# A spectral convolution kernel: weight transfers of the middle phase in 1 KB pieces on two queues, mode transfers on GpSimd's queue

**Profiler page.** One profiled execution on the slowest core, in us unless ns is written; L12 is line 12 of the kernel. 1 busy time (PEld: TensorE's weight loads), 2 busy tenths in 40 slices (PEclk: granted clock), 3 DMA queues, 4 the chain that ended last, 5 costly groups with the idle time before them and its releaser, 6 DMA issues.

```text
span 3210.4 us, 80894 instructions
## 1 busy us (share of the span) xinstructions
PE 2633.3 (82%) x29611; PEld 2213.8 (69%) x29611; DVE 2513.4 (78%) x3800; ACT 1759.5 (55%) x2339; POOL 1055.7 (33%) x821
## 2 busy tenths in 40 slices
PE   5999994223248997899799889979988997999999
PEld 2434442222237896898789779968977896898998
DVE  5777773222248998899799889979997997999998
ACT  4676671000036566566556656655665565666665
POOL 2343440000003442343344244424424442443444
PEclk9999997666668999999899999999999998999999
DMA  9999979999944664565556466555646565565665
GB/s 280 332 336 292 311 224 225 216 218 217 217 94 113 141 148 104 128 152 114 132 129 140 98 148 138 131 120 130 145 95 145 134 149 120 113 147 110 137 142 130
DMA packets 1222497, 529.15 MB, mean 165 GB/s; under 512 B 540120, under 2 KB 1211864, under 8 KB 1218136
## 3 DMA queue, kind: packets, MB, share of 16 engines
q1 hardware_dynamic: 1210420, 479.35, 64.4%
q10 hardware_dynamic: 10628, 37.75, 4.3%
q0 software_dynamic: 1184, 8.39, 0.7%
HBM read 370.25 MB, written 155.19 MB: 164 GB/s over the span
## 4 chain that ended last, share of the span: by engine, by line
PE 34%; DVE 17%; issue 13%; DMA 4%; ACT 1%; POOL 1%; DVEq 1%; SPq 0%; POOLq 0%; ACTq 0%
PE ps L840 24%; PE ps L814 4%; PE ps L808 4%; DMA b_xt<-x 4%; DVE b_th L1161 3%; DVE b_zl L1197 3%; DVE b_ob L1215 2%; DVE b_ob L1210 2%; DVE b_ob L1211 2%; POOL b_vb L1307 1%; DVE b_vb L1192 1%; DVE b_vb L1193 1%; ACT b_zh L969 1%; PE ps L790 0%; DVE b_xm L1067 0%
## 5 line engine op out<-in xcount | busy, mean ns | idle before, releaser
L1307 POOL TENSOR_TENSOR b_vb<-b_yb 128x512 f32<-128x512 f32 x512 | 542.4, 1077 | 1622.7 <-ACT b_yb L962 1534.3
L1197 DVE SCALAR_TENSOR_TENSOR b_zl<-b_vb,b_sc,b_zh 128x1024 f16<-128x1024 f32 x512 | 657.1, 1314 | 109.1 <-ACT b_zh L969 107.6
L840 PE MATMUL ps<-b_wh,b_zh 128*128 128x192 f16 (+2 forms) x6080 | 632.8, 241 | 35.2 <-DVE b_ob L1215 30.8
L969 ACT ACTIVATE b_zh<-b_vb,b_sc 128x1024 f16<-128x1024 f32 x512 | 569.7, 1142 | 140.1 <-DVE b_vb L1193 125.3
L840 PE MATMUL ps<-b_wh,b_zl 128*128 128x192 f16 (+2 forms) x6080 | 625.7, 240 | 0.0
L840 PE MATMUL ps<-b_wl,b_zh 128*128 128x192 f16 (+2 forms) x6080 | 624.4, 239 | 0.0
L840 PEld LDWEIGHTS ps<-b_wh,b_zh 128*128 128x128 f16 x6080 | 497.5, 99 | 110.7 <-DVE b_ob L1215 40.1
L962 ACT ACTIVATE b_yb<-ps 128x512 f32<-128x512 f32 x512 | 303.4, 597 | 430.9 <-PE ps L814 428.0
L840 PEld LDWEIGHTS ps<-b_wh,b_zl 128*128 128x128 f16 x6080 | 500.2, 99 | 25.3
L840 PEld LDWEIGHTS ps<-b_wl,b_zh 128*128 128x128 f16 x6080 | 499.1, 99 | 25.0
L808 PE MATMUL ps<-cst,b_xt 128*128 128x128 f32 x2048 | 328.3, 284 | 116.3 <-DMA b_xt<-x 60.5
(11 more groups left out here) (162 smaller groups left out, 3277.9 us busy)
## 6 DMA issues: line engine op xcount, KB each, us to landing
room<-x SPq DMA_DIRECT2D x256, 512.0 KB, 5.7
b_xt<-x SPq DMA_DIRECT2D x256, 512.0 KB, 6.8
out<-b_ob SPq DMA_DIRECT2D x256, 512.0 KB
b_om<-modes_o ACTq DMA_DIRECT2D x32, 512.0 KB, 10.0
modes_o<-m_o ACTq DMA_DIRECT2D x64, 192.0 KB
modes_x<-a_xc POOLq DMA_DIRECT2D x8, 1024.0 KB, 5.9
room<-L_conv_w_pos_r SPq DMA_DIRECT2D x4, 2048.0 KB, 21.9
room<-L_conv_w_pos_i SPq DMA_DIRECT2D x4, 2048.0 KB, 28.1
```

Of the source, the lines that this page charges most:

```text
L840: last = nc.tensor.matmul(ps[:, CV + i, (row + q0) * C:(row + q1) * C], z[:, pair % RING, part, :], w[:, part, q0:q1, :].rearrange("p q o ...
L969: nc.scalar.activation(z_slot(zh, n), v_slot(n), ACT.Copy, scale=col["rstd"]).then_inc(z_hi, 1)
L1197: v.scalar_tensor_tensor(z_slot(zl, n), v_slot(n), col["rstd"], z_slot(zh, n), ALU.mult, ALU.subtract).then_inc(z_lo, 1)
L1307: nc.gpsimd.tensor_tensor(vb[:, n % 4, :, 0:2, :], cols[:, :, :, 0:PH], cols[:, :, :, 1:1 + PH], ALU.subtract)\
```

**Old kernel.**

| | us |
|---|---|
| time, median of 3 runs | 3203.94 |
| lowest, highest | 3200.68, 3210.15 |
| the profiled execution, own time | 3212.13 |
| its span in the trace | 3210.4 |

**Task.**

```python
u_ft = jnp.fft.rfft2(u, axes=(1, 2))
w_pos = jax.lax.complex(w_pos_r, w_pos_i)          # each (64, 64, 32, 32): i, o, kx, ky
w_neg = jax.lax.complex(w_neg_r, w_neg_i)
top = einsum('bxyi,ioxy->bxyo', u_ft[:, :M1, :M2, :], w_pos)
bot = einsum('bxyi,ioxy->bxyo', u_ft[:, h - M1:, :M2, :], w_neg)
...
x = x + _L0_conv_ref(_gn(x), L0_conv_w_pos_r, L0_conv_w_pos_i, L0_conv_w_neg_r, L0_conv_w_neg_i)
x = x + _L1_conv_ref(_gn(x), L1_conv_kernels, 0)
```

**Patch.** A weight buffer now holds 8 kx: one row of it is 1 KB, and a pair of chunks shares it. There are two such buffers (`room` and `m_w`) in the place of four of half the size, so that the space is the same. Real parts are issued by SyncE, imaginary parts by ScalarE; the first imaginary part is issued by ScalarE behind its last copies of phase A, the next real part when phase M begins. A later real part waits until both chunks of the pair before the last have been multiplied; an imaginary part stands in ScalarE's program behind its copies of those chunks. GpSimd issues the mode loads (each once VectorE has read the buffer) and the stores. The loops of ScalarE and GpSimd are unrolled. What is computed, and each engine's operations on data, stay as they were.

```diff
--- before.py
+++ after.py
@@ -209,9 +209,9 @@
             nc.vector.tensor_copy(w_sq[:, :], ps[:, 2, 0:1])
 
 
-def weight_chunks(w_pair):
-
-    return [w.rearrange("i o (m k) y -> m i o (k y)", k=KC) for w in w_pair]
+def weight_pairs(w_pair):
+
+    return [w.rearrange("i o (m k) y -> m i o (k y)", k=2 * KC) for w in w_pair]
 
 
 def phase_a(nc, x, w_pos, modes_x, ps, con, con_in, ident, ones, mean0, dev0, room, w_first):
@@ -283,11 +283,8 @@
 
             sync.wait_ge(dft_done, NCH)
             sync.wait_ge(sq_done, NCH)
-            first = room[:, :].rearrange("p (u o m) -> p u o m", u=2, o=C)
-            w_v = weight_chunks(w_pos)
-            for u in range(2):
-                for ri in range(2):
-                    sync.dma_start(first[C * ri:C * ri + C, u, :, :], w_v[ri][u]).then_inc(w_first[u], 16)
+            first = room[:, :].rearrange("p (o m) -> p o m", o=C)
+            sync.dma_start(first[0:C, :, :], weight_pairs(w_pos)[0][0]).then_inc(w_first[0], 16)
 
         @block.tensor
         def _(pe):
@@ -400,6 +397,11 @@
                 image(b)
             for q in range(NKB):
                 take_modes(B - 1, q)
+
+            act.wait_ge(dft_done, NCH)
+            act.wait_ge(sq_done, NCH)
+            first = room[:, :].rearrange("p (o m) -> p o m", o=C)
+            act.dma_start(first[C:P, :, :], weight_pairs(w_pos)[1][0]).then_inc(w_first[0], 16)
 
         @block.vector
         def _(dve):
@@ -516,63 +518,42 @@
     with ExitStack() as ctx:
         sb = lambda name, shape, dt=F32: ctx.enter_context(nc.sbuf_tensor(name, shape, dt))
         sem = lambda name: ctx.enter_context(nc.semaphore(name))
-        wt_first = room[:, :].rearrange("p (u o m) -> p u o m", u=2, o=C)
-        wt_rest = sb("m_w", [P, NW - 2, C, MC])
-        wt = lambda u: wt_first[:, u] if u < 2 else wt_rest[:, u - 2]
+        wt_rest = sb("m_w", [P, C, 2 * MC])
+        wt = [room[:, :].rearrange("p (o m) -> p o m", o=C), wt_rest[:, :, :]]
         xs = sb("m_x", [P, 2, B, MC])
         st = sb("m_s", [P, 2, MC, 4 * B])
         ot = sb("m_o", [P, 2, KC, KT * C])
         seed = sb("m_seed", [1, 2, 8])
         rstd = sb("m_rstd", [P, 6, B])
-        w_in = w_first + [sem(f"w_in{u}") for u in range(2, NW)]
+        w_in = w_first
         xs_in = [sem(f"xs_in{u}") for u in range(2)]
         s_ready, o_done, o_evac, norm_step = sem("s_ready"), sem("o_done"), sem("o_evac"), sem("norm_step")
         var_ready, sqrt_done = sem("m_var_ready"), sem("m_sqrt_done")
         o_stored = [sem(f"o_stored{u}") for u in range(2)]
         block = ctx.enter_context(nc.Block())
         xs_v = modes_x.rearrange("b p (m e) -> m p b e", e=MC)
-        w_v = [weight_chunks(pair) for pair in (w_pos, w_neg)]
+        w_v = [weight_pairs(pair) for pair in (w_pos, w_neg)]
         o_v = modes_o.rearrange("q b (m k) (t e) -> m t (q b) k e", k=KC, t=TQ)
-        HALF = NM // 2
+        NJ = NM // 2
+        HALF = NJ // 2
+
+        def part_of(j, ri):
+            return wt[j % 2][C * ri:C * ri + C, :, :], w_v[j // HALF][ri][j % HALF]
 
         @block.sync
         def _(sync):
-            def load_w(sign, m_half, u):
-                for ri in range(2):
-                    sync.dma_start(wt(u)[C * ri:C * ri + C, :, :], w_v[sign][ri][m_half]).then_inc(w_in[u], 16)
-
-            def load_x(m, u):
-                sync.dma_start(xs[:, u, :, :], xs_v[m]).then_inc(xs_in[u], 16)
-
-            def multiplied(n):
-
-                sync.wait_ge(o_done, n * KC + (KC + GIVEN))
-
-            for u in range(NW):
-                if u < 2:
-                    load_x(u, u)
-                else:
-                    load_w(0, u, u)
-            for u in range(NW):
-                multiplied(u + 1)
-                load_x(u + 2, u % 2)
-                load_w(0, u + NW, u)
-
-            with sync.Fori(1, HALF // NW + 1) as t:
-                for u in range(NW):
-                    multiplied(t * NW + (u + 1))
-                    load_x(t * NW + (u + 2), u % 2)
-                    load_w(1, (t - 1) * NW + u, u)
-            for u in range(2):
-                multiplied(NM - NW + u + 1)
-                load_x(NM - NW + u + 2, u % 2)
+            for j in range(1, NJ):
+                if j >= 2:
+                    sync.wait_ge(o_done, (2 * j - 3) * KC + (2 * KC + GIVEN))
+                sync.dma_start(*part_of(j, 0)).then_inc(w_in[j % 2], 16)
 
         @block.tensor
         def _(pe):
             with pe.Fori(0, NM // NW) as t:
                 for w in range(NW):
                     u = w % 2
-                    pe.wait_ge(w_in[w], t * 32 + 32)
+                    if w % 2 == 0:
+                        pe.wait_ge(w_in[w // 2], t * 32 + 32)
                     pe.wait_ge(s_ready, t * NW + (w + 1))
                     for k in range(KC):
                         pe.wait_ge(o_evac, t * (NW * KC) + (KC * w + k + 1))
@@ -580,7 +561,7 @@
                             for tq in range(TQ):
                                 mode = k * NKY + tq * KT + i
                                 last = nc.tensor.matmul(ps[32 * tq:32 * tq + 32, KC * u + k, C * i:C * i + C],
-                                                        st[:, u, mode, :], wt(w)[:, :, mode], start=True, stop=True)
+                                                        st[:, u, mode, :], wt[w // 2][:, :, MC * u + mode], start=True, stop=True)
                         last.then_inc(o_done, 1)
 
         @block.vector
@@ -616,21 +597,40 @@
 
         @block.scalar
         def _(act):
-            for u in range(2):
-                act.dma_start(seed[:, u, :], con_in).then_inc(o_stored[u], 16)
+            act.dma_start(*part_of(1, 1)).then_inc(w_in[1], 16)
             act.wait_ge(var_ready, 1)
             nc.scalar.activation(rstd[:, 4, :], rstd[:, 3, :], ACT.Sqrt).then_inc(sqrt_done, 1)
-            with act.Fori(0, NM // 2) as t:
-                for u in range(2):
-                    act.wait_ge(o_stored[u], t * 64 + 16)
-                    for k in range(KC):
-                        act.wait_ge(o_done, t * (2 * KC) + (KC * u + k + 1 + KC) + GIVEN)
-                        nc.scalar.activation(ot[:, u, k, :], ps[:, KC * u + k, :], ACT.Copy).then_inc(o_evac, 1)
-                    act.wait_ge(o_evac, t * (2 * KC) + (KC * u + KC + 8))
-                    for tq in range(TQ):
-                        act.dma_start(o_v[t * 2 + u, tq], ot[32 * tq:32 * tq + 3 * B, u, :, :]).then_inc(o_stored[u], 16)
+            for n in range(NM):
+                u = n % 2
+                act.wait_ge(o_stored[u], n // 2 * 64 + 16)
+                for k in range(KC):
+                    act.wait_ge(o_done, KC * n + (k + 1 + KC) + GIVEN)
+                    nc.scalar.activation(ot[:, u, k, :], ps[:, KC * u + k, :], ACT.Copy).then_inc(o_evac, 1)
+                if u == 1 and n // 2 + 2 < NJ:
+                    act.dma_start(*part_of(n // 2 + 2, 1)).then_inc(w_in[n // 2 % 2], 16)
+
+        @block.gpsimd
+        def _(pool):
+            def load_x(n):
+                pool.dma_start(xs[:, n % 2, :, :], xs_v[n]).then_inc(xs_in[n % 2], 16)
+
+            def store(n):
+                u = n % 2
+                pool.wait_ge(o_evac, KC * n + (KC + 8))
+                for tq in range(TQ):
+                    pool.dma_start(o_v[n, tq], ot[32 * tq:32 * tq + 3 * B, u, :, :]).then_inc(o_stored[u], 16)
+
             for u in range(2):
-                act.wait_ge(o_stored[u], NM // 2 * 64 + 16)
+                load_x(u)
+            for u in range(2):
+                pool.dma_start(seed[:, u, :], con_in).then_inc(o_stored[u], 16)
+            for n in range(NM):
+                if n + 2 < NM:
+                    pool.wait_ge(s_ready, n + 1)
+                    load_x(n + 2)
+                store(n)
+            for u in range(2):
+                pool.wait_ge(o_stored[u], NM // 2 * 64 + 16)
 
 
 def phase_b(nc, x, out, modes_x, modes_o, ps, con, con_in, ident, ones, halves, taps, w_sq, mean0, dev0, fi_hi, fi_lo):
```

**Outcome.** The kernel now needs 4.0% less time.

| | before | after |
|---|---|---|
| median, us | 3206.33 | 3079.4 |
| lowest, highest, us | 3200.68, 3210.15 | 3074.24, 3083.19 |
| ratio, 95% interval | | 0.9604 [0.9583, 0.9626] |
| span of the profiled execution, us | 3210.4 | 3081.3 |
| phase M begins (first weight or mode load of its own), us | 525.1 | 524.0 |

The change saves 126.9 us (3206.33 - 3079.4). The traces put all of it in phase M, which takes 258.2 us where it took 389.9 (131.7 us less); phase B takes 2299.2 us where it took 2295.4, a difference of 0.2%.

A forecast was written before the change was run, and what follows sets the result against it. Phase M was taken as bound by weight transfers in 512-byte rows: 408 us at 216 GB/s becoming 315 at 280 gives 93 us, less 12 at the ends, about 80. 3204 - 80 = 3124 us, 8 in 10 between 3085 and 3170.

The forecast's parts named there:

- the phase was bound by its transfers: Phase M, 600 to 680 us: TensorE busy 22.9 of 80 us, DMA share 1.17 at only 216 GB/s.
- the 512-byte rows, 4 KB apart in DRAM, were the limit: Phase M: weight rows, 67.1 of 88.1 MB, limit; half as many packets, twice as long, on two queues should come faster.
- The rate of 280 GB/s: Phase M's estimated new rate, between 216 and phase A's 337 GB/s: 315 us for 88.1 MB, giving 93 us back.
- The sum: Phase M: 88.1 MB take 408 us at 216 GB/s, 315 at 280; 93 us back less 12, about 80.
- The costs at the ends: Phase M: 5 us idle DMA from a late first imaginary part; 7 us more for two chunks behind the last byte.
- The mode loads: Phase M: their wait behind weights, 18.5 us to landing, is removed; no separate gain in the sum.
- The way to end slower: Phase M: GpSimd's mode-row descriptors or ScalarE held in a 4 MB issue limit at 28 us per chunk, not 25; about 3250 us.

**Why the prediction was right in its direction and wrong in its size.**

**The cause of the gain: weights now fill both halves of the partitions at once.** A weight part, real or imaginary, fills 64 of the 128 partitions. On one queue the parts came one after the other, and such a stream moved some 205 GB/s whether its pieces were 512 bytes (the kernel before) or 1 KB (the kernel after with all later weights on SyncE's queue: 3194.4 us, so 115 us of the 127 gained are lost). With real parts on one queue and imaginary parts on another, both halves fill together: 385 GB/s in even stretches, 359 as the mean of 80 us inside the phase, and 3079.4 us. That it is the half, and not the queue, two runs show: two queues that fill the same half at a time took 3174.2 us with stretches at 205 GB/s, and one queue whose parts were spread over all 128 partitions took 3077.4 us with stretches near 385 (its weights lie in the wrong places, its transfers are of the same bytes). What in the path to 64 partitions gives the 205 GB/s, the engines or the memory's ports, no run here separates. The Trainium skill, "SBUF — State Buffer", section "Door 1: The DMA port swizzle", says that partitions 0 to 63 are reached through 8 of 16 ports and puts the limit near 218 GB/s against 436 for all 128. The 205 GB/s here agree. The same page, section "Can I just issue two DMAs to hit both halves?", says no, with 6% measured. Here the measurement differs: the second queue raised the mean of the same 80 us from 246 GB/s (1 KB, one queue) to 359.

**That the phase was bound by its transfers: right.** TensorE worked 22.9 of 80 us, the DMA engines had a share of 1.17, and when the weights came faster the phase shrank from 389.9 to 258.2 us.

**That the 512-byte rows, 4 KB apart in DRAM, were the limit: wrong.** This is the step that failed. The prediction took the length of the pieces for the limit, and named the two queues only in passing; it never asked which partitions a transfer fills. With 512-byte pieces put back and the two queues kept the kernel took 3107.5 us: the length is worth 28 us, and only beside the other half, where it lifts even stretches from 348 to 385 GB/s. With all later weights on one queue, the 1 KB pieces and GpSimd's queue together gained 12 us (3194.4), less than GpSimd's queue alone (3180.0). That the time fell as far as forecast, and further, was luck: the same change also brought the second queue, and with it the other half.

**The rate of 280 GB/s, with phase A's 337 as the ceiling: too low, and this put the time outside the range.** No mechanism stood behind the 280, only its place between two measured rates. The phase ran at 31.4 us for a pair of chunks (11.0 MB, so 351 GB/s), where two chunks had taken 50.9. The estimate of 280 gave 3124 us, the low end of the range, 3085 us, stood for some 320 GB/s, and 3079.4 was measured. Phase A's 337 GB/s was no ceiling of the engines, since even stretches of phase M now run at 385; TensorE was busy for 74.8 of 80 us there, but why phase A stays below 385 was not tested. That phase M averages 351 and not 385 goes at least in part with the two buffers: SyncE waited 187.9 us for TensorE to free one, and between 622 and 626.4 us the rate fell to 245 GB/s. The sum was also too large in its base: it spread 88.1 MB over the phase, though the first 8.4 MB of weights are issued at the end of phase A in both kernels. Counted from the first product to the start of the last two chunks, the 14 chunks between took 353.0 us before (537.5 to 890.5) and 213.2 after (541.6 to 754.9), 139.8 less, where the sum gives 157 (408 - 251) for the measured 351 GB/s; with the two ends below, 132.9 are left, and the beginning of phase B moved by as much (915.0 to 782.1).

**The costs at the ends, 5 us at the start and 7 at the end: near at the start, but by another path, and too high at the end.** The prediction took 5 us of idle DMA for a first imaginary part that starts late. The engines stood idle for 10 us (499 to 509 us: 0 GB/s, where 208 were moved before), yet no product waited for that part. The first product came 4.1 us later (541.6 against 537.5) because VectorE waited 5.5 us for the first mode load, which it had not done before. At the end 27.3 us lay between the start of the last two chunks and phase B, where 24.5 did: 2.8 us more, since the kernel before also had two chunks left there.

**The mode loads: a gain that the sum did not hold.** The prediction said that their wait behind the weights goes, and priced it at nothing. Moving mode loads and stores alone to GpSimd made the kernel before 26 us faster (3180.0 us, 239 GB/s as the mean of the same 80 us where it was 216), and putting them back made the new one 35 us slower (3114.3 us). The 249 us that VectorE waited for modes in the kernel before were mostly the weights' time in disguise: with modes early, TensorE waited for weights.

**The way to end slower, 28 us for a chunk by GpSimd's descriptors or a blocked ScalarE: did not happen, and was far off.** GpSimd's issue of a mode load takes 0.9 us and its four stores 2.3, some 3.3 us for a chunk. ScalarE's issues of 4 MB parts in phase M took 0.6 to 2.0 us. On SyncE alone, with both parts in one queue, the second part's issue took 25.6 us; with both queues on the same half, ScalarE's own issues took up to 18.8 us. So an issue can hold ScalarE, but that needs a backlog in its queue, and the change left too little of one.

**What to carry to other kernels.**

A busy share of the DMA engines does not say that they move what they can: divide it by the packets, and compare the bytes per second with another transfer of the same trace. If a stream fills only 64 partitions, give the other 64 their own queue at the same time, or spread each transfer over all 128; here either is worth some 115 us of 3206 with pieces of 1 KB (two queues with pieces of 512 bytes: 72.5 us), and only behind that does the length of the pieces count (28 us). The spreading was timed only with weights in the wrong places; a kernel that uses it needs products laid out for it, and their cost was not measured. A load that an engine waits for may stand behind the true bottleneck in its queue; moving it shows which one it is.

**What the runs showed of the hardware that was not expected.**

- Weight packets took 48 ns (512 bytes) and 81 ns (1 KB) into one half of the partitions at a time, and 31 ns and 50 ns into both. These are means of 60 us; in stretches with weights alone the rate was some 205 GB/s into one half at either length.
- With all later weights on one queue, the rate rose from 205 to 400 GB/s while GpSimd's four stores and a mode load, 1.25 MB between 607 and 612 us, were in flight beside them.
- Parts of 4 MB issued on the two queues within 0.01 us of each other (626.40 and 626.41 us) landed 33.5 and 40.0 us later, so the queues drift apart by some us, and even stretches still held near 385 GB/s.
- The issue of a 4 MB part took 0.5 to 2.0 us in phase M of the kernel after, also where the part ahead of it in its queue, issued some 25 us before, had not landed; it took 25.6 us right behind another such part, issued 3.9 us before.
